# The V projection of 15 head pairs as seven-product block matrices in a stage of its own

## The diff under test

V leaves the turns. After the Q stage a new stage makes V of pairs 1 to 15 in four groups (three pairs, then four in each). A group's weights are cut into 2 by 2 blocks of output features and of input width, the context into 2 by 2 blocks of width and tokens, and V comes from seven block products, with four sums of weight blocks on GpSimd or VectorE and four differences of context blocks made once. Each product of a group is 4 token tiles by 2 by 3 matmuls, of 512 columns (384 in the first group). The results are stored to DRAM (`v_spill`), and each turn loads the V of its pair back (1 MB). V of pair 0 is stored there from where the first stage left it. K of pair 1 is made by the seven-product scheme too, in the first turn.

A turn of the loop is now on the tensor engine: scores of the pair, K of the next pair, output products of the pair before, PV of the pair. The first turn has no output products; the scores of pair 0 stand before the last product of the last V group. PSUM banks, semaphores and the order of the loads follow from that. The core of the diff:

```diff
+VG = 4
+VPAIRS = ((1, 4), (4, 8), (8, 12), (12, 16))
+VN = tuple((hi - lo) * DH for lo, hi in VPAIRS)
+VFORMS, VCOPIES, VPOSTS, VTILES = 7, 12, 16, 4
...
+        v_spill = nc.dram_tensor("v_spill", (P, B, H * DH), F32, kind="Internal").ap()
...
+        R11, R21, R22, R12 = WK, WV, WQ, WO
+        RING = (WK, WQ, WV, WO)
+        V_RAW = (R11, R21, R12, R12, R21, R11, R22)
...
+        out_banks = [proj_ps[3], score_ps[0], score_ps[1], proj_ps[0], proj_ps[1], proj_ps[2], proj_ps[3], score_ps[0]]
+        pv_banks = [score_ps[1], proj_ps[0], proj_ps[1], proj_ps[2]]
+        score_banks = [turn_ps, pv_ps, score_ps[0], score_ps[1]]
+        vx_ps, vy_ps = [score_ps[0], score_ps[1], turn_ps, pv_ps], proj_ps
...
+            sp.wait_ge(v0_stored, 16)
+            for t in range(2):
+                sp.wait_ge(v_stored[("21a", "21b")[t]], 16 * VG)
+                load_v(0, t)
+            load_q(1)
+            refill_k(0)
+            for n in ("11", "12", "22"):
+                sp.wait_ge(v_stored[n], 32 * VG)
+            for t in range(2):
+                exchange(0, t)
+
+            def turn(a):
+                load_bias(a + 1)
                 for t in range(2):
-                    exchange(p - 1, t)
-                if isinstance(p, int):
-
-                    sp.wait_ge(kt_done, 3)
-                    sp.wait_ge(kt_hi_done, 1)
-                    sp.wait_ge(kt_lo_done, 1)
-                    load_block(3, k_buf[:, 0:2, :], 1, 0)
-                load_q(p)
-                load_bias(p + 1)
-                sp.wait_ge(k_lo, p * PRODUCTS)
-                load_w(WK, p + 2)
-                refill(WV, p + 2)
-                refill(WO, p + 1)
-
-            turn(1)
-            with sp.Fori(2, LAST) as p:
-                turn(p)
+                    sp.wait_ge(pv_done, a * UNITS - UNITS + 2 * t + 2)
+                    load_v(a, t)
+                load_q(a + 1)
+                refill(WO, a)
+                if not isinstance(a, int):
+                    refill_k(a)
+                for t in range(2):
+                    exchange(a, t)
+
+            with sp.Fori(1, LAST - 1) as a:
+                turn(a)
+            load_bias(LAST)
+            for t in range(2):
+                sp.wait_ge(pv_done, (LAST - 2) * UNITS + 2 * t + 2)
+                load_v(LAST - 1, t)
...
+            def v_first_sums(g):
+
+                pool.wait_ge(vw_in[R21], 16 * (g + 1))
+                wait_v_lo(pool, g, 0)
+                pool.tensor_tensor(v_raw(g, R11), v_raw(g, R11), v_raw(g, R21), ALU.subtract).then_inc(v_sums, 1)
+                pool.wait_ge(vw_in[R22], 16 * (g + 1))
+                pool.wait_ge(v_sums, g * SF + 1)
+                pool.tensor_tensor(v_raw(g, R21), v_raw(g, R21), v_raw(g, R22), ALU.add).then_inc(v_sums, 1)
+
+            def v_second_sums(g):
+
+                pool.wait_ge(v_sums, g * SF + 2)
+                wait_v_lo(pool, g, 1)
+                pool.tensor_tensor(v_raw(g, R21), v_raw(g, R22), v_raw(g, R11), ALU.subtract).then_inc(v_sums, 1)
+                wait_v_lo(pool, g, 2)
+                pool.wait_ge(v_sums, g * SF + 3)
+                pool.tensor_tensor(v_raw(g, R12), v_raw(g, R12), v_raw(g, R21), ALU.subtract).then_inc(v_sums, 1)
+
+            def v_last_sums(g):
+
...
+            def v_add(g, k, m, dst, ps, add, after):
+
+                dve.wait_ge(v_prod, g * (VFORMS * VTILES) + k * VTILES + m + 1)
+                if after:
+                    dve.wait_ge(v_post, g * VPOSTS + after)
+                dve.tensor_tensor(dst[:, m, 0:VN[g]], ps[m][:, 0:VN[g]], add[:, m, 0:VN[g]], ALU.add).then_inc(v_post, 1)
...
+            def v_product(g, k, x, banks, start, free):
+
+                wait_v_lo(pe, g, k)
+                for m in range(VTILES):
+                    free(m)
+                    for c in range(2):
+                        for n, (l, r) in enumerate(((0, 0), (1, 0), (0, 1))):
+                            w = v_form(g, r, k)[:, c * VN[g]:(c + 1) * VN[g]]
+                            mm = pe.matmul(banks[m][:, 0:VN[g]], x[l][:, c, m * P:(m + 1) * P], w, start=(start and c == 0 and n == 0),
+                                           stop=(c == 1 and n == 2), skip_group_check=not start)
+                    mm.then_inc(v_prod, 1)
...
+            def v_group(g):
+                v_product(g, 0, VB["11"], vx_ps, True, posted(g - 1, 13) if g else lambda m: pe.wait_ge(xt_raw_done, B))
+                if g == 0:
+                    pe.wait_ge(kt_lo_done, 1)
+                v_product(g, 1, KT1, vy_ps, True, posted(g - 1, 9) if g else stage_a_left)
+                v_product(g, 2, VB["21"], vx_ps, False, copied(g, 0))
+                v_product(g, 3, VB["22"], vy_ps, False, copied(g, 4))
+                if g == 0:
+                    pe.wait_ge(kt_lo_done, 2)
+                v_product(g, 4, KT2, vx_ps, True, copied(g, 8))
+                if g == 0:
+                    pe.wait_ge(kt_lo_done, 3)
+                v_product(g, 5, KT3, vy_ps, True, posted(g, 2, 2))
+                if g == 0:
+                    pe.wait_ge(kt_lo_done, TF)
+                if g < VG - 1:
+                    v_product(g, 6, KT4, vx_ps, True, posted(g, 1, 2))
+                    return
+                pe.wait_ge(v_post, g * VPOSTS + 8)
+                for u in range(UNITS):
+                    scores(0, u)
+                v_product(g, 6, KT4, vy_ps, True, posted(g, 9))
+
+            for g in range(VG):
+                v_group(g)
...
-            def v_and_out(p):
-                a = p - 1
-                v_chunk(p, 0)
-                v_chunk(p, 1)
-
-                pe.wait_ge(proj_copied, v_before(p))
-                pv(a, 0)
-                pv(a, 1)
-                v_chunk(p, 2)
-                v_chunk(p, 3)
-                pv(a, 2)
-                pv(a, 3)
-                pe.wait_ge(w_lo_done[WO], p)
+            def all_scores(a):
+
+                pe.wait_ge(q_in, a * 16)
+                pe.wait_ge(k_copied, (a - 1) * COPIES + COPIES)
+                pe.wait_ge(k_post, (a - 1) * KPOSTS + KPOSTS)
+                pe.wait_ge(k_sum, a)
+                for u in range(UNITS):
+                    scores(a, u)
+
+            def out_all(a):
+                pe.wait_ge(w_lo_done[WO], a)
                 for b in range(B):
...
+            k_stage(0)
+            pe.wait_ge(v_post, VG * VPOSTS)
+            values(0)
+            with pe.Fori(1, LAST - 1) as a:
+                all_scores(a)
+                k_stage(a)
+                out_all(a)
+                values(a)
+
+            all_scores(LAST - 1)
+            k_stage(LAST - 1)
+            out_all(LAST - 1)
+            all_scores(LAST)
+            values(LAST - 1)
             pe.wait_ge(w_lo_done[WO], LAST)
-            out_proj(LAST, 0, True)
+            open_out(0)
             turn(LAST, 0)
...
```

More of the change, by code:

```diff
@@ L239, in build, with v_on_pool, v_lo_count, wait_v_lo @@
         ffn_done, final_done = sem("ffn_done"), sem("final_done")
+        def v_on_pool(g, n):
+            return n in (1, 2) or (n == 0 and g > 0)
+        def v_lo_count(g, n):
+            if v_on_pool(g, n):
+                return n if g == 0 else 2 + 3 * (g - 1) + n + 1
+            if g == 0:
+                return 1 if n == 0 else n - 1
+            return 5 + 4 * (g - 1) + n - 2
+        def wait_v_lo(engine, g, n):
+            engine.wait_ge(vp_lo if v_on_pool(g, n) else vd_lo, v_lo_count(g, n))
         block = ctx.enter_context(nc.Block())
@@ L275, in _, with load_v_block @@
             sp.wait_ge(wv_half_lo, 1)
-            for k in (WK, WV, WQ):
-                sp.wait_ge(w_lo_done[k], 1)
-                load_w(k, 1)
+            def load_v_block(g, r):
+                sp.dma_start(v_raw(g, r), v_weights[g, (R11, R12, R21, R22).index(r)][:, 0:2 * VN[g]]).then_inc(vw_in[r], 16)
+            sp.wait_ge(w_lo_done[WK], 1)
+            load_v_block(0, R11)
+            sp.wait_ge(w_lo_done[WV], 1)
+            load_v_block(0, R21)
+            sp.wait_ge(w_lo_done[WQ], 1)
+            load_w(WQ, 1)
             def load_forms(i):
@@ L316, in _, with store_v, after_lo @@
             sp.wait_ge(s_step, NQ * SF)
-            load_block(2, w_raw[:, WQ, :].rearrange("p (c s) -> p c s", c=2), 1, 1)
+            load_v_block(0, R22)
             sp.wait_ge(qs_lo, NQ * SF)
-            load_w(WO, 0)
+            load_v_block(0, R12)
             q_phase(NQ - 1)
+            def store_v(g, which, buf, j, t, n):
+                h0 = VPAIRS[g][0] * HP * DH + j * VN[g]
+                sp.dma_start(v_spill[:, 4 * t + 2 * n:4 * t + 2 * n + 2, h0:h0 + VN[g]],
+                             buf[:, 2 * n:2 * n + 2, 0:VN[g]]).then_inc(v_stored[which], 16)
+            def after_lo(g, n):
+                wait_v_lo(sp, g, n)
+            for g in range(VG):
+                after_lo(g, 3)
+                load_v_block(g + 1, R12) if g < VG - 1 else load_w(WO, 0)
+                after_lo(g, 4)
```

(259 more changed lines are left out.)

321 lines of the change are left out of this document (148 added, 173 removed).

## The computation

```python
h_q = (x @ w_q.T).reshape(b, lq, H, DH)
h_k = (key_value_states @ w_k.T).reshape(b, lk, H, DH)
h_v = (key_value_states @ w_v.T).reshape(b, lk, H, DH)
score = jnp.einsum('bqhd,bkhd->bhqk', h_q, h_k)
score = score + position_bias[None]
...
score = jax.nn.softmax(score, axis=-1)
...
attn = jnp.einsum('bhqk,bkhd->bqhd', score, h_v).reshape(b, lq, H * DH)
out = attn @ w_out.T
return hidden_states + out
```

## Where the time went without the edit

| what | value |
|---|---|
| time, median of 3 runs | 866.15 us (866.02 to 866.61) |
| the profiled execution's own time | 864.54 us |
| its span in the trace | 862.8 us |
| TensorE (PE) busy | 846.6 us, 98% of the span |
| VectorE (DVE) busy | 526.6 us, 61% |
| ScalarE (ACT) busy | 370.5 us, 43% |
| GpSimd (POOL) busy | 405.4 us, 47% |
| DMA, mean | 130 GB/s, 111.84 MB |
| granted TensorE clock | 1.0 of full speed |

### Profiler output for the unedited kernel

One profiled execution on the slowest core, in us unless ns is written; L12 is line 12 of the kernel. 1 busy time (PEld: TensorE's weight loads), 2 busy tenths in 40 slices (PEclk: granted clock), 3 DMA queues, 4 the chain that ended last, 5 costly groups with the idle time before them and its releaser, 6 DMA issues.

```text
span 862.8 us, 15524 instructions
## 1 busy us (share of the span) xinstructions
PE 846.6 (98%) x5044; PEld 749.9 (87%) x5044; DVE 526.6 (61%) x907; ACT 370.5 (43%) x1040; POOL 405.4 (47%) x374
## 2 busy tenths in 40 slices
PE   8999999998999999999999999999999999999998
PEld 7878888887899989898999989898999989897786
DVE  6885555659474564747374654747373755658862
ACT  5664444444443444434343534434343434453410
POOL 1476666666664536272544536272634546243200
PEclk9999999999999999999999999999999999999999
DMA  9144554455343525243332524242433515342001
GB/s 315 51 151 153 161 189 161 146 183 177 104 166 110 176 73 169 81 151 122 128 130 95 176 73 152 97 152 102 147 112 112 170 60 171 126 142 98 2 25 73
DMA packets 51765, 111.84 MB, mean 130 GB/s; under 512 B 6816, under 2 KB 24224, under 8 KB 49824
## 3 DMA queue, kind: packets, MB, share of 16 engines
q1 hardware_dynamic: 51744, 111.57, 38.2%
HBM read 77.99 MB, written 33.55 MB: 129 GB/s over the span
## 4 chain that ended last, share of the span: by engine, by line
PE 88%; DVE 4%; POOL 3%; issue 2%; DMA 1%; ACT 1%; SPq 1%; POOLq 0%; DVEq 0%
PE proj_ps L1331 40%; PE proj_ps L1510 13%; PE proj_ps L1566 11%; PE score_ps L1362 3%; PE score_ps L1396 3%; PE proj_ps L1741 3%; PE pv_ps L1566 2%; PE turn_ps L1566 2%; PE pv_ps L1396 2%; PE turn_ps L1396 2%; PE pv_ps L1362 1%; PE turn_ps L1362 1%; PE proj_ps L1759 1%; DMA acc<-in_x 1%; PE pv_ps L1331 1%
## 5 line engine op out<-in xcount | busy, mean ns | idle before, releaser
L413 POOL TENSOR_TENSOR w_lo<-w_raw,w_hi 128x1024 fp32r<-128x1024 f32 x34 | 81.6, 2405 | 150.6 <-ACT w_hi L567 150.6
L1331 PE MATMUL proj_ps<-w_hi,ct_hi 128*128 128x256 f32 x512 | 146.3, 286 | 0.2 <-DVE w_lo L932 0.2
L1331 PE MATMUL proj_ps<-w_lo,ct_hi 128*128 128x256 f32 x512 | 144.8, 283 | 0.0
L1331 PE MATMUL proj_ps<-w_hi,ct_lo 128*128 128x256 f32 x512 | 144.8, 283 | 0.0
L424 POOL TENSOR_TENSOR comb<-mask_add,bias_sb 128x1024 f32<-128x1024 f32 x32 | 77.3, 2437 | 132.4 <-DVE attn L1095 132.4
L587 ACT ACTIVATE attn<-attn,neg_max 128x128 f32<-128x128 f32 x256 | 99.3, 390 | 49.1 <-DVE neg_max L1084 49.1
L1117 DVE TENSOR_TENSOR acc<-proj_ps,acc 128x512 f32<-128x512 f32 x112 | 77.4, 692 | 67.4 <-PE proj_ps L1331 66.6
L1331 PEld LDWEIGHTS proj_ps<-w_hi,ct_hi 128*128 128x128 f32 x512 | 98.1, 192 | 1.4 <-DVE w_lo L932 0.4
L1331 PEld LDWEIGHTS proj_ps<-w_hi,ct_lo 128*128 128x128 f32 x512 | 98.1, 192 | 0.6
L1331 PEld LDWEIGHTS proj_ps<-w_lo,ct_hi 128*128 128x128 f32 x512 | 98.1, 192 | 0.0
L1331 PE MATMUL proj_ps<-w_hi,tf_hi 128*128 128x512 f32 x240 | 95.3, 397 | 1.4 <-ACT v_sb L572 1.4
(11 more groups left out here) (252 smaller groups left out, 2087.5 us busy)
## 6 DMA issues: line engine op xcount, KB each, us to landing
w_raw<-in_weights SPq DMA_DIRECT2D x67, 512.0 KB, 3.2
q_spill<-attn SPq DMA_DIRECT2D x60, 256.0 KB, 2.9
block_spill<-block_sb SPq DMA_DIRECT2D x30, 512.0 KB, 2.6
attn<-block_spill SPq DMA_DIRECT2D x120, 128.0 KB, 2.9
qt<-q_spill SPq DMA_DIRECT2D x15, 1024.0 KB, 5.2
acc<-in_x SPq DMA_DIRECT2D x4, 512.0 KB, 8.9
bias_sb<-in_bias SPq DMA_DIRECT2D x16, 128.0 KB, 4.9
out<-attn SPq DMA_DIRECT2D x8, 256.0 KB, 2.0
```

What stands on the lines that cost most here:

```text
L413: pool.tensor_tensor(lo, w_raw[:, k, :], hi.bitcast(F32), ALU.subtract).then_inc(w_lo_done[k], 1)
L1331: mm = pe.matmul(o, lhs(l, n), rhs(r, n), start=(start and n == 0 and m == 0), stop=(stop and n == terms - 1 and m == 2))
```

## A guess before measuring

The prediction took the tensor engine to bound the kernel where the change acts. Of 31 us saved, less 14 for the first turn, 4 for the last pair and 3 entering the V stage, 10 us remained: 856 us, range 843 to 868.

## Timing with the edit

Run time stayed within half a per cent, down by 0.3%.

The changed kernel takes 863.62 us (median, 861.54 to 865.62), the kernel before 866.26 us in the same runs: a ratio of 0.997, 95% interval 0.9956 to 0.9984. It is faster by some 2.6 us, a quarter of the 10 us that were forecast.

A forecast was written before the change was run, and what follows sets the result against it.

The forecast's parts named there:

- the last pair: At the end of the kernel: its softmax loses the V chunks as cover, an allowed loss of 4 us.
- the way into the V stage: At the entry to the new V stage: an allowed loss of 3 us.
- the wait of the first turn: First turn: probabilities' DRAM round trip queues behind V store and loads, covered only by K's 9.5 us; about 14 us waiting.
- The matmuls saved: Tensor engine: 173 us of V projection removed, 143.5 added, 1.4 saved on first pair's K; 31 us off.
- The short turn holds: Remaining turns: some 27.5 us of tensor work, in which 22.4 us of vector work still fit.
- The strongest way to end slower: Short turns: each waits 2 us for queued probabilities or full vector engine, 28 us over 14, 884 us; chance of slower 0.12.

The follow-up runs named there:

- the order alone: The changed kernel with Q and K loads early, lower right V stores ahead, and pair 0's first half of probabilities stored and read before V loads: 859.25 us.

## Review

### Why the prediction had the direction right and the size wrong

The forecast was 856 us (843 to 868), a gain of 10 us: 31 us of matmul time saved, less 14 for a wait in the first turn, 4 for the last pair, and 3 for the way into the V stage. The direction was right and the time of 863.62 us lies in the range, but the gain was 2.6 us. The step that failed is the price of the way into the V stage, 3 us forecast and 10.3 measured; the wait of the first turn, 14 forecast and 19 measured, is the second.

The main cause of the small gain: in the traces about 29 of the 31 us saved on TensorE were lost again, 19 in the first turn and 10 in the V stage. The first turn is the larger part. There the probabilities of pair 0 go through DRAM on the queue on which V of this pair and Q and K of the next work have just been asked for, 2.5 MB. The store of the first half was issued at 362.43 us and took 9.4 us where 3.5 are usual, and TensorE stood for 15.3 us and then 1.6. With nothing changed but the order of the transfers and of the softmax around that one turn the kernel took 853.16 us, 10 us less.

That the time still fell owes something to luck. Losses that the forecast had too small or had not seen took some 15 us more than it allowed; some 8 us came back where it had not looked: the last pair cost 3 us less than allowed, and 5.4 us of waits and slow starts left with the old turns. By this sum the change would have been slower than the kernel before without those 5.4 us.

Point by point, on the traces:

- **The matmuls saved: right.** V was 15 pairs of 11.5 us; seven block products at 0.227 us for each 512-column matmul, and some 29 us for the group with 384 columns, come to 143.5 us. With the six K matmuls that is 31 us (30.6 unrounded), and the distances between the starts in the trace bear it out wherever no wait intervenes.
- **The short turn holds: right.** The strongest way to end slower that the forecast named was a wait of 2 us in each of 14 turns. A turn takes 27.56 us, the sum of its matmuls, and TensorE is busy through all of it, with 22.0 us of work on VectorE beside it.
- **The wait of the first turn: right in kind, too small.** Forecast 14 us, measured 19: from the end of K at 361.0 us to the next scores at 383.53, less the 3.56 us that PV takes. Of these, 16.9 us are waits. The other 2 are PV itself, which ran at half its usual speed behind the wait: eight records took 2.05 us instead of 1.05. The forecast had not counted that. Nor does its 14 follow from its terms: 2.5 MB at 5.2 us for each MB and hops of 2.9 us, less 9.5 us of K, give 9 us with the two hops of one half and 15 with those of both, and the last V store has no price in it. The hop of the store was 2.6 us on the page before, not 2.9.
- **What made that wait: shown.** With the loads of Q and K (1.5 MB) issued earlier and nothing else moved, the wait fell to 10.3 us and the time to 857.79 us. With only the softmax of pair 0 made earlier, so that its second half was ready some 3.4 us sooner, the time was 864.32 us, no different from the change. So the queue order set the wait. With the first half of the probabilities ahead of V as well, 9.5 us of waits stayed (859.25 us); with the early softmax and the second half's store ahead of V on top, 5.5 (853.16 us). How much of that last step is the softmax and how much the place of the store was not tried.
- **The way into the V stage: the step that failed.** Forecast 3 us, measured 10.3: from 193.99 us, where the Q stage's last matmul was through, to 351.31, less 3.49 us of scores, the stage took 153.8 us and not 143.5. The waits are 7.1 us, all in the first group and in the first half of the second: 1.8 before the first product, 2.5 before the fourth, 1.6 before the second group's fourth, and smaller ones. Behind the 2.5 us wait came a stretch at half the clock, in which eleven matmul starts spread over 3.2 us instead of 1.7. The reason for the 2.5 us wait is a chain of GpSimd work, and it is shown: the low part of a context difference that only the seventh product reads stood ahead of the form and the two sums that the fourth product needs. With it moved behind them the wait was 0.6 us and the kernel took 861.2 us. Whether the half clock belongs to that wait is open: of five executions with a wait of 2.15 to 2.49 us at this place, three went on at half clock and two at full. The 3 us of the forecast were an allowance without a row behind it; it had not followed how the first group, which starts with most of its forms and sums still to be made, gets them. The cause of the other waits, among them the 1.8 us before the first product, was not tried, and stays open.
- **Small terms.** The last pair costs 1.0 us more than before, not 4. The Q stage ends 2.3 us later, which was not foreseen; 1.1 of that is there before its first product. And before the change the stretch from the first scores (191.71 us) to the last pair's first output product (777.17) took 585.5 us where its matmuls by their starts come to some 580.1; these 5.4 us of waits and slow starts went away with the code that had them, and the forecast did not credit them. These three were not tried by themselves. Together: 30.6 saved, less 29.7 (19.0, 10.3 and 0.4 of smaller ones), plus 5.4, less 2.3 and 1.0, is 3.0 us, the difference of the two spans (862.8 and 859.8).

By the times the two losses add up: with the first half of the probabilities ahead of V and the context difference moved, the kernel took 854.54 us, 4.7 us below the order alone. The trace of an execution of 859.47 us does not bear this out, as there the shorter V stage was mostly followed by a longer wait in the first turn (6.9 us and not 5.3), so that they are separate is not shown.

### What to carry to other kernels

When work is taken out of a loop into a stage of its own, the loop can gain all that the sum says while the seams eat it: cost the first pass of the new stage, where most forms are still to be made, and the first turn of the loop, where the loads of all that comes next are asked for at once. On one DMA queue the short round trip on the critical path belongs ahead of the prefetches; look at which transfer stands in front of it, not at the mean bandwidth (57% of the DMA engines' time in a turn that waited for nothing). And mend one limit at a time but expect the next: the early softmax was worth nothing with the queue as it was (864.32 us against 863.62), and brought 6 us together with a better place for the store it feeds, once the loads were out of the way (853.16 against 859.25).

### What the runs showed of the hardware

A wait of TensorE can cost more than its length. In the changed kernel's first turn the granted clock (the number ahead of the DMA share, behind the five busy times) was at half, 1.2 of 2.4 GHz, and PV began in it, at 2.05 us for eight records that take 1.05 otherwise:

```profile
368.00:370.00 2.00, 0.00 (x0) 0.00 (x0) 0.00 (x0) 0.00 (x0) 0.61 (x1) 0.50 0.97 379
...
376.00:378.00 2.00, 1.70 (x8) 1.73 (x9) 0.00 (x0) 0.00 (x0) 2.00 (x4) 0.50 0.24 98
378.00:380.00 2.00, 2.00 (x10) 1.76 (x9) 0.69 (x1) 0.60 (x1) 2.00 (x2) 0.50 0.74 201
```

TensorE had done nothing for 15 us before. The Trainium skill, "TensorE: Matmul & The Clock Gate", Part 1, says that the clock follows how busy the array has lately been; the trace agrees. A short wait has this price in some executions only: 2.48 us before the fourth V product were followed by a clock of 0.50 (214 to 216 us), and 2.45 us at the same place, in the run with Q and K loaded early, by a clock of 1.00.

VectorE slows down beside GpSimd. The low part of a V form, one subtraction of two SBUF tensors, took between 0.94 and 3.03 us on it, over two sizes:

```profile
L1226 DVE TENSOR_TENSOR w_lo<-w_raw,w_hi x17: 944/1226/3027, 193.5 to 330.8; 128x1024 fp32r<-128x1024 f32 x12, 128x768 fp32r<-128x768 f32 x5
```

The first, of 128x768, took 2.43 us while GpSimd worked on a subtraction of two SBUF tensors too; a sum of the same size right behind it, with GpSimd idle, took 0.96. The Trainium skill, "GPSIMD Engine Reference", section "Specifications", says that the two engines share their SBUF interfaces and get in each other's way when a VectorE instruction has two SBUF inputs, and these two durations agree with it.
